# First batch's modulation rows by one broadcast matmul, with loads and side work in another order

### What does this kernel compute?

```python
mod = (_silu(c) @ wmod).reshape(8, 6, 1, -1)
sa, ca, ga, sb, cb, gb = (mod[:, 0], mod[:, 1], mod[:, 2], mod[:, 3], mod[:, 4], mod[:, 5])
ga = (2 * (ga >= 0) - 1) * jnp.maximum(jnp.abs(ga), 0.25)
gb = (2 * (gb >= 0) - 1) * jnp.maximum(jnp.abs(gb), 0.25)
h = _layernorm(x) * (1 + ca) + sa
x = x + ga * mamba_and_mlp(h)      # rmsnorm, in_proj, causal conv, scan over time, out_proj, MLP
h = _layernorm(x) * (1 + cb) + sb
x = x + gb * moe(h)                # top-1 of 16 experts, the 160 highest values of each expert
```

### What was edited?

Ahead of everything, one matmul with `silu(c)` of batch 0 repeated over 128 columns makes that batch's shift and scale rows on all partitions, and a second one adds 1 to the scale; chunk 0 reads them from PSUM instead of from the rows that return from DRAM. The modulation of all batches becomes a piece of side work on PE, ACT and DVE, with the rest of its weights in a load of its own. Loads are issued in another order. The scaling of the convolution taps goes from POOL to DVE, the negation of `A` from DVE to ACT, the diagonal matrices to a place of their own on POOL, and the constant -0.5 is written by POOL instead of loaded. Every place in `AT` is given anew.

```diff
-    "LN_V": (-99.0, -97.98, -97.96, -97.94, -94.96),
-    "LNA_V": (-98.46, -97.97, -97.95, -97.93, 26.41),
-    "DELTA_P": (-94.91, 9.0, 27.0, 45.52, 58.01),
-    "DU_P": (-95.6, 9.08, 28.78, 45.63, 60.53),
-    "R_VALUES_V": (79.57,),
-    "SQ_A": (-98.1, -97.97, -93.89, 8.03, 28.05),
-    "RMSA_A": (-98.06, -97.92, 1.53, 11.53, 29.53),
-    "HT_A": (-97.98, -95.74, 9.54, 28.0, 47.01),
-    "SILU1_A": (-97.95, 4.01, 20.61, 40.01, 52.01),
-    "SZ1_A": (-97.9, 5.22, 22.96, 40.09, 53.19),
-    "SOFT_A": (-96.28, 8.02, 27.67, 47.03, 59.0),
-    "GELU0_A": (24.01, 44.0, 55.6, 77.0, 79.05),
-    "TR_T": (-99.0, -97.92, 7.41, 24.03, 44.56),
-    "XM0_T": (-98.49, -97.91, 16.0, 33.0, 47.53),
-    "XM1_T": (-97.98, -96.4, 16.97, 35.06, 50.5),
-    "XP_T": (-97.95, 4.01, 20.01, 39.51, 51.49),
-    "UP2_T": (23.0, 41.03, 53.53, 76.0, 79.07),
-    "R_VAL_T": (79.12, 79.13, 79.16, 79.18, 79.23, 79.62),
-    "R_BEF_T": (79.17, 79.31, 84.83),
-    "RMS_P": (-98.09, -97.93, -49.54, 9.07, 28.14),
-    "BASE_S": (45.64, 61.68, 77.71, 96.71, 96.71),
-    "GATE_S": (4.9, 17.53, 30.6, 48.03, 64.63),
...
+    "LN_V": (-88.01, -44.06, -22.08, 4.24, 11.74),
+    "LNA_V": (-77.02, -33.07, -11.09, 9.24, 33.82),
+    "DELTA_P": (-66.03, 12.49, 26.653, 45.49, 60.245),
+    "DU_P": (-44.06, 13.49, 29.49, 45.735, 60.735),
+    "R_VALUES_V": (79.68,),
+    "SQ_A": (-81.55, -40.82, 3.49, 19.49, 35.327),
+    "RMSA_A": (-75.73, -11.74, 7.653, 28.163, 44.49),
+    "HT_A": (-69.91, -5.92, 12.327, 31.49, 47.588),
+    "SILU1_A": (-58.28, 5.653, 20.735, 38.49, 50.653),
+    "SZ1_A": (-35.01, 9.49, 22.653, 40.653, 52.653),
+    "SOFT_A": (-17.55, 12.653, 28.653, 47.784, 60.735),
+    "GELU0_A": (25.196, 44.163, 56.327, 75.196, 79.42),
+    "TR_T": (-83.78, -22.92, 9.49, 25.49, 46.49),
+    "XM0_T": (-76.18, -15.32, 15.735, 34.327, 47.56),
+    "XM1_T": (-68.57, -7.71, 16.49, 34.653, 47.84),
+    "XP_T": (-53.35, 3.49, 20.49, 39.653, 51.49),
+    "UP2_T": (23.163, 41.327, 54.588, 73.392, 79.314),
+    "R_VAL_T": (79.51, 79.588, 79.706, 79.745, 79.823, 79.862),
+    "R_BEF_T": (79.627, 79.784, 79.902),
+    "RMS_P": (-55.04, -22.08, 2.49, 19.49, 41.49),
+    "BASE_S": (52.49, 72.49, 79.327, 79.49, 79.817),
+    "GATE_S": (-33.07, 31.49, 33.49, 79.163, 79.653),
...
+    "MOD_A": (-93.18,),
+    "NEGA_A": (-87.36,),
+    "MOD_V": (-66.03,),
+    "TAPS_V": (-55.04,),
+    "MOD_T": (-91.39,),
+    "DIAG_P": (-77.02,),
...
+        silu_0 = sb("silu_0", [D, P])
...
+        mod_0 = ps[:, 4, 0:2 * D]
+        mod_ps = [ps[:, 3, :], ps[:, 5, :]]
...
-            sp.dma_start(w_mod[:], a["w_mod"]).then_inc(S["ld_mod"], 16)
+            sp.dma_start(w_mod[:, 0:2 * D], a["w_mod"][:, 0:2 * D]).then_inc(S["ld_mod"], 16)
             sp.dma_start(x[:, chunk(0), :], a["x"][:, chunk(0), :]).then_inc(S["ld_x"][0], 16)
-            sp.dma_start(consts[:], a["consts"]).then_inc(S["ld_const"], 16)
-            sp.dma_start(cols[:], a["cols"]).then_inc(S["ld_w"], 16)
-            sp.dma_start(chan[:], a["chan"]).then_inc(S["ld_w"], 16)
             sp.dma_start(w_in[:], a["w_in"]).then_inc(S["ld_conv"], 16)
             sp.dma_start(w_conv[:].rearrange("p s e -> p (s e)"), a["conv"].to_broadcast([D, TAPS * DI])
                          ).then_inc(S["ld_conv"], 16)
+            sp.dma_start(consts[:], a["consts"]).then_inc(S["ld_const"], 16)
+            sp.dma_start(cols[:], a["cols"]).then_inc(S["ld_w"], 16)
+            sp.dma_start(w_mod[:, 2 * D:], a["w_mod"][:, 2 * D:]).then_inc(S["ld_mod_rest"], 16)
+            sp.dma_start(chan[:], a["chan"]).then_inc(S["ld_w"], 16)
...
-            gp.wait_ge(S["ld_conv"], 32)
-            nc.gpsimd.tensor_tensor(w_conv[:], w_conv[:], w_in[:, 0:DI].unsqueeze(1).to_broadcast([D, TAPS, DI]), ALU.mult
-                                    ).then_inc(S["w_conv_ok"], 1)
-            gp.wait_ge(S["ld_const"], 16)
-            gp.wait_ge(S["ld_w"], 16 * 4)
-            for j in range(NH):
-                nc.gpsimd.tensor_tensor(diag_d[:, j, :], ident, chan[:, j, 2:3].to_broadcast([P, P]), ALU.mult
-                                        ).then_inc(S["diag_ok"], 1)
-            step(nc.gpsimd.tensor_copy(pay[:, :, 3 * D], token1))
+            step(nc.gpsimd.memset(half[:], -0.5))
+
+            def diagonals(k):
+                gp.wait_ge(S["ld_const"], 16)
+                gp.wait_ge(S["ld_w"], 16 * 4)
+                for j in range(NH):
+                    nc.gpsimd.tensor_tensor(diag_d[:, j, :], ident, chan[:, j, 2:3].to_broadcast([P, P]), ALU.mult
+                                            ).then_inc(S["diag_ok"], 1)
+                step(nc.gpsimd.tensor_copy(pay[:, :, 3 * D], token1))
...
+            nc.scalar.activation(silu_0[:], c_t[:, 0:1].to_broadcast([D, P]), ACT.Silu).then_inc(S["silu_0_ok"], 1)
             nc.scalar.activation(silu_c[:], c_t[:], ACT.Silu).then_inc(S["silu_c_ok"], 1)
-            act.wait_ge(S["mod_mm"], 2)
-            nc.scalar.activation(mod[:, 0:CH], side[0][0:NB, :], ACT.Copy).then_inc(S["mod_raw"], 1)
-            nc.scalar.activation(mod[:, CH:6 * D], side[1][0:NB, 0:6 * D - CH], ACT.Copy).then_inc(S["mod_raw"], 1)
-            use_table(EXP_LN)
-            act.wait_ge(S["ld_w"], 16 * 4)
-            act.wait_ge(S["ld_const"], 16)
-            nc.scalar.activation(neg_a[:], chan[:, :, 3:], ACT.Exp).then_inc(S["neg_a_raw"], 1)
+
+            def keep_modulation(k):
+                act.wait_ge(S["mod_mm"], 2)
+                nc.scalar.activation(mod[:, 0:CH], mod_ps[0][0:NB, :], ACT.Copy).then_inc(S["mod_raw"], 1)
+                nc.scalar.activation(mod[:, CH:6 * D], mod_ps[1][0:NB, 0:6 * D - CH], ACT.Copy).then_inc(S["mod_raw"], 1)
+
+            def negative_a(k):
+                use_table(EXP_LN)
+                act.wait_ge(S["ld_w"], 16 * 4)
+                nc.scalar.activation(neg_a[:], chan[:, :, 3:], ACT.Exp).then_inc(S["neg_a_raw"], 1)
+                act.wait_ge(S["neg_a_raw"], 1)
+                nc.scalar.activation(neg_a[:], neg_a[:], ACT.Copy, scale=-1.0).then_inc(S["neg_a_ok"], 1)
...
+            def modulation(k):
                 dve.wait_ge(S["mod_raw"], 2)
+                v.memset(ps[:, 0:4, :].rearrange("p k (b t) -> p (k b) t", t=T)[:, :, 0:1], 0.0).then_inc(S["decay_zeroed"], 1)
...
+                if k == 0:
+                    dve.wait_ge(S["mod_0_mm"], 1)
+                    step(v.tensor_tensor(hk, hk, mod_0[:, D:2 * D].unsqueeze(1).to_broadcast([P, TB, D]), ALU.mult))
+                    settle()
+                    v.tensor_tensor(hk, hk, mod_0[:, 0:D].unsqueeze(1).to_broadcast([P, TB, D]), ALU.add
+                                    ).then_inc(S["h_ok"], 1)
+                    return
...
+            def scale_taps(k):
+                dve.wait_ge(S["ld_conv"], 32)
+                v.tensor_tensor(w_conv[:], w_conv[:], w_in[:, 0:DI].unsqueeze(1).to_broadcast([D, TAPS, DI]), ALU.mult
+                                ).then_inc(S["w_conv_ok"], 1)
...
-            beside(-99, -98.5)
-            modulation()
-            dve.wait_ge(S["neg_a_raw"], 1)
-            v.tensor_scalar(neg_a[:], neg_a[:], -1.0, None, ALU.mult).then_inc(S["neg_a_ok"], 1)
-            beside(-98.5, 0)
+            beside(-99, 0)
...
-            pe.wait_ge(S["silu_c_ok"], 1)
-            mm(side[0][0:NB, :], silu_c[:], w_mod[:, 0:CH], start=True, stop=True).then_inc(S["mod_mm"], 1)
-            mm(side[1][0:NB, 0:6 * D - CH], silu_c[:], w_mod[:, CH:6 * D], start=True, stop=True
-               ).then_inc(S["mod_mm"], 1)
-            pe.wait_ge(S["ld_const"], 16)
+            pe.wait_ge(S["silu_0_ok"], 1)
+            pe.wait_ge(S["ones_ok"], 1)
+            mm(mod_0, silu_0[:], w_mod[:, 0:2 * D], start=True, stop=False, skip_group_check=True)
+            mm(mod_0[:, D:2 * D], ones[:], ones[:], start=False, stop=True, skip_group_check=True).then_inc(S["mod_0_mm"], 1)
+
+            def modulation(k):
+                pe.wait_ge(S["silu_c_ok"], 1)
+                pe.wait_ge(S["ld_mod_rest"], 16)
+                mm(mod_ps[0][0:NB, :], silu_c[:], w_mod[:, 0:CH], start=True, stop=True).then_inc(S["mod_mm"], 1)
+                mm(mod_ps[1][0:NB, 0:6 * D - CH], silu_c[:], w_mod[:, CH:6 * D], start=True, stop=True
+                   ).then_inc(S["mod_mm"], 1)
...
```

More of the change, by code:

```diff
@@ L63 @@
-    "R_VALUES_V": (79.57,),
[L64 to L68, removed]
-    "SQ_A": (-98.1, -97.97, -93.89, 8.03, 28.05),
-    "RMSA_A": (-98.06, -97.92, 1.53, 11.53, 29.53),
-    "HT_A": (-97.98, -95.74, 9.54, 28.0, 47.01),
-    "SILU0_A": (-97.96, 1.5, 20.0, 40.0, 52.0),
-    "SILU1_A": (-97.95, 4.01, 20.61, 40.01, 52.01),
-    "SZ0_A": (-97.94, 5.15, 22.02, 40.02, 52.12),
@@ L75 @@
-    "SZ1_A": (-97.9, 5.22, 22.96, 40.09, 53.19),
-    "DBC_A": (-97.94, 6.5, 23.37, 42.0, 54.01),
-    "DP0_A": (-97.9, 7.13, 26.6, 47.0, 57.1),
-    "DP1_A": (-97.42, 8.0, 26.74, 47.02, 59.0),
-    "SOFT_A": (-96.28, 8.02, 27.67, 47.03, 59.0),
-    "SQ2_A": (19.03, 36.03, 49.63, 69.0, 79.0),
-    "RMS2A_A": (21.0, 37.44, 51.06, 72.24, 79.02),
```

(136 more changed lines are left out.)

### Where does the old version spend its time?

How to read it: one execution, slowest core, us unless ns; L and a number is a source line. 1 busy time by engine, 2 the same in 40 slices (tenths; PEclk the granted TensorE clock), 3 DMA queues, 4 the chain that set the end, 5 groups by cost and what they waited for, 6 DMA issues and landing times. The chain is left out here.

```text
span 457.2 us, 4142 instructions
## 1 busy us (share of the span) xinstructions
PE 326.8 (71%) x1115; PEld 173.4 (38%) x1115; DVE 320.1 (70%) x496; ACT 226.2 (49%) x480; POOL 281.9 (62%) x220
## 2 busy tenths in 40 slices
PE   2277885699865787989678893887766788509760
PEld 0143331243332243335264361443244436208750
DVE  3555547597799899598489789897476799703450
ACT  3187996259754346674539954446514310103320
POOL 1436459698768989683789857876712115730575
PEclk9995985689995999899789987898895755558885
DMA  5824664887643535362524543154300083339011
GB/s 162 310 95 121 158 160 99 261 233 172 186 119 70 156 116 165 93 187 83 138 47 138 174 128 80 27 130 130 82 0 25 0 317 132 123 127 304 21 41 33
DMA packets 39640, 58.77 MB, mean 129 GB/s; under 512 B 3676, under 2 KB 24233, under 8 KB 39362
## 3 DMA queue, kind: packets, MB, share of 16 engines
q1 hardware_dynamic: 37954, 54.32, 42.1%
q0 software_dynamic: 1664, 4.20, 2.6%
HBM read 49.03 MB, written 9.74 MB: 129 GB/s over the span
## 5 line engine op out<-in xcount | busy, mean ns | idle before, releaser
L512 POOL TENSOR_TENSOR arena<-arena 128x1024 f32<-128x1024 f32 (+1 forms) x80 | 152.3, 1924 | 32.8 <-DMA arena<-bc_rows 23.6
L1255 PE MATMUL ps<-arena,consts 128*128 128x512 f32 x256 | 137.6, 674 | 19.3 <-DVE arena L912 19.3
L901 DVE TENSOR_TENSOR_SCAN ps<-ps,arena 128x1024 f32<-128x1024 f32 (+1 forms) x60 | 111.8, 1863 | 35.1 <-ACT ps L726 22.5
L726 ACT ACTIVATE ps<-arena,neg_a 128x510 f32<-128x510 f32 (+1 forms) x160 | 89.0, 588 | 6.8 <-DVE arena L901 6.8
L1255 PEld LDWEIGHTS ps<-arena,consts 128*128 128x128 f32 x256 | 51.8, 215 | 91.0 <-issue 52.2
L912 DVE TENSOR_TENSOR arena<-ps,arena 128x1024 f32<-128x1024 f32 (+1 forms) x60 | 60.6, 1011 | 7.6 <-PE ps L1255 2.7
L523 POOL TENSOR_TENSOR arena<-arena 128x1024 f32<-128x1024 f32 (+1 forms) x20 | 38.3, 1916 | 24.4 <-PE ps L1255 14.1
L589 ACT ACT_TABLE_LOAD x35 | 44.9, 1283 | 1.3 <-PEq L1462 0.7
L901 DVE TENSOR_TENSOR_SCAN arena<-ps,arena 128x1024 f32<-128x1024 f32 (+1 forms) x20 | 37.1, 1856 | 8.8 <-ACT ps L726 7.5
L1158 PE MATMUL ps<-h_t,w_conv 128*128 128x512 f32 (+7 forms) x80 | 34.0, 584 | 4.7 <-ACT h_t L628 3.8
L723 ACT ACTIVATE ps<-consts 128x4 f32<-128x4 f32 (+1 forms) x58 | 9.9, 171 | 53.4 <-DVE arena L912 52.5
(11 more groups left out here) (155 smaller groups left out, 460.9 us busy)
## 6 DMA issues: line engine op xcount, KB each, us to landing
arena<-bc_rows SPq DMA_DIRECT2D x48, 512.0 KB, 5.2
arena<-bc_rows SPq DMA_DIRECT2D x32, 256.0 KB, 5.1
arena<-in_w_e SPq DMA_DIRECT2D x2, 2048.0 KB, 9.9
xe_rows<-base SPq DMA_DIRECT2D x20, 192.5 KB, 6.2
arena<-xe_rows SPq DMA_DIRECT2D x5, 514.0 KB, 8.1
mod_b<-mod_rows SPq DMA_DIRECT2D x3, 768.0 KB, 7.3
arena<-xe_rows SPq DMA_DIRECT2D x5, 256.0 KB, 4.2
pay<-mod_rows SPq DMA_DIRECT2D x8, 128.0 KB, 7.6
```

What stands on the lines that cost most here:

```text
L512: nc.gpsimd.tensor_tensor(drive[:, k % DRIVES, 0:NH * w].rearrange("p (h t) -> p h t", h=NH), du[:, c % 2, :, 0:w], rows[:, k % ROWS, 0:1, ...
L726: nc.scalar.activation(to[:, :, 1:T], delta[:, c % 2, j, 0:w].rearrange("p (b t) -> p b t", t=T)[:, :, 1:T], ACT.Exp, scale=neg_a[:, j, n_ ...
L901: v.tensor_tensor_scan(to[:, 0:n], decay[k % 2][:, 0:n], drive[:, k % DRIVES, 0:n], 0.0, ALU.mult, ALU.add).then_inc(S["scanned"], 1)
L1255: ins = mm(ysum[:, a:a + CH], ident, src[:, a:a + CH], start=False, stop=(k % STEPS == STEPS - 1), skip_group_check=True)
```

### How long did it take before?

| | |
|---|---|
| time, median of 3 runs | 459.46 us (457.24 to 461.52) |
| time of the profiled execution | 459.01 us |
| its span | 457.2 us |
| busy PE / DVE / ACT / POOL | 326.8 / 320.1 / 226.2 / 281.9 us |
| 0 to 42 us: busy PE / DVE / ACT / POOL | 18.36 / 19.16 / 22.71 / 14.44 us |
| 240 to 310 us: busy PE / DVE / ACT / POOL | 55.22 / 63.01 / 44.91 / 54.04 us |
| step 0 begins (first scan) | 41.88 us |

### Did it help?

The edit saved 5.3% of the run time.

The changed kernel takes 433.71 us (median of 4 runs, 428.98 to 434.82), the kernel before 458.35 us beside it. The ratio is 0.9474 (95% interval 0.936 to 0.959): 24.6 us less, where 454.0 us was predicted with a range down to 446 us. The profiled execution took 434.37 us, with a span of 432.6 us. Its granted clock over the whole span was 0.846, against 0.82 before.

The account below looks back on a forecast made before the run. It took a serial chain ahead of step 0, DVE, POOL and PE taking turns in the loop, and sends waiting for ranks as bounds: 459.5 - 2 (start) - 2 (routing) - 1.5 (loop) = 454.0 us, range 446 to 463 us.

Parts of the forecast that it names:

- new places between step 0 and step 79: Loop: the 80 steps get new places without less work; 1.5 us gained, with a wide margin.
- The start: Ahead of step 0: chunk 0 skips the DRAM trip, squares start at 15.3 instead of 17.04 us; 2 us gained in all.
- the load of the other modulation weights: Ahead of step 0: this load, queued behind input projection and taps, was estimated at 9.7 us.
- The routing: Behind the loop: ranks of tiles 3 to 7 added up earlier save 3 us at most at the sends; 2 us counted.
- The way to the other side: Loop: moved pieces of chunks 1 and 3 stall each chunk by 2 us more, giving 465 us; chance of slower 0.19.

### Why was the prediction wrong?

**The main cause.** The kernel got faster because the side work meets the scan at other steps. With nothing but the new places between step 0 and step 79, and the start and the routing as before, the kernel took 437.7 us against 459.05 us, 21.3 us of the 24.6 (24.5 us by the ratio, 0.9466). With all the rest of the change and the old places in the loop it took 456.0 us, 3.0 us less. DVE's work in the loop stayed about the same (231.9 and 233.3 us busy) while the loop went from 292.9 to 274.1 us from first to last scan: idle time went, above all the waits of scans for decays that ACT made late (30 to 14 us). Ahead of such decays ACT stood in its list at side work, waiting for PE; these waits fell from 36 to 18 us. In two more traces with the new places in the loop they were 19 and 22 us, with the scans' waits for decays at 15 and 13 us, and in one more with the old places there, 35 and 25 us. The traces show these waits fall together; no run takes one of them away alone.

**The step that failed.** The prediction gave new places between step 0 and step 79 a gain of 1.5 us "with a wide margin", on the ground that the work stays the same. That term was 21 to 24.5 us. The work does stay about the same, but of the 293 us of the loop DVE, which does every scan, was idle for 61 us, and 20 us of this went. The waits by engine, over the stretch from first to last scan, show this idle time in the trace of before, 30 us of it waits for ACT's decays; the argument stopped at "no less work" and put no number on it, and the lower end of its range, 446 us, lay only 8 us below the forecast.

**The start.** It was predicted that chunk 0's rows would come earlier but that ACT would square them late, behind the exponential of A, at 15.3 us. They were squared at 14.04 us. The mechanism was right; the sum was off mainly by the load of the other modulation weights, which was put at 9.7 us and had landed by 8.73 us. The gain at the first scan was put at 2 us and was 3.8 us between the two traces. How much of it is the new start is not settled. With the old start the first scan came at 41.9 to 44.4 us in five traces, and at 39.4 to 42.8 us in three in which the first norms of chunks 2 to 4 had gone into the loop; with both it came at 38.1 and 38.3 us. With the new start and these norms put right ahead of step 0 it came at 45.2 us.

**The routing.** A gain of 2 us was predicted because ranks of tiles 3 to 7 are added up earlier. POOL did come to them sooner (48.1 us behind the last scan instead of 49.7), but the next group's ranks then were the later ones (58.1 instead of 57.9), and the last send ended 72.1 us behind the last scan in both kernels. With the old order put back the sends ended at 71.6 us, and the times (ratios 0.950 and 0.947) can't be told apart. So the 2 us of this term did not come. The 2.0 us by which the time behind the last scan was shorter lie after the sends, in experts and output, which the change does not touch; kernels with the same order there differ by as much (119.9 to 124.6 us).

**The way to the other side.** That pieces of chunks 1 and 3 would stall and cost 2 us a chunk was the rival at 465 us. Such losses exist, but only in part of a schedule: with the places of the pieces ahead of the scan alone the kernel took 465.2 us.

**What of the loop's places did it.** Shown is that neither half of them carries the gain: the pieces behind the scan alone gave 458.9 us, those ahead of it alone 465.2 us, both 437.7 us. In both halves alone ACT still waited 31 to 37 us for PE. The half behind the scan took 10 us of idle time from DVE in the loop, but 8 us came back as longer instructions (240.1 instead of 231.9 us busy), most of them ones with two SBUF inputs that now ran beside POOL. Two local stalls were undone by their own few places; each stretch got shorter by what was expected (3.9 us at steps 72 to 79, 5.2 us at steps 40 to 44), and the times hardly moved (457.8 and 457.6 us). Of the first, the interval leaves open whether none or all reached the time; of the second, at most 2.6 us did. Moving PE's gate transposes later without ACT's copy of them cost 19 us, as ACT then waited 28.8 us for them instead of 8.7 us. One visible collision between a moved and an unmoved piece was taken away and the loss stayed (467.6 against 465.2 us). Why the full set is 27 to 34 us better than its halves would add up to is not settled. That an unmoved partner piece holds up a moved one is shown once, by the late transposes, and was not enough to explain the front half's loss.

**The clock.** PE's mean granted clock in the loop rose from 0.87 to 0.93, and its busy time there fell by 6.7 us. It does not explain the main part: with only the pieces behind the scan moved it was 0.91, as with the full set of places (0.91), and these two executions took 458.4 and 445.0 us. A share of a few us is not excluded. The five executions with the full set of places alone took 433.8 and 434.8 us at a granted clock of 0.875 and 0.863 over the span, and 437.7 to 445.0 us at 0.843 to 0.845; no run separates the two. No engine was full in the loop before: PE was busy for 80% of it, DVE for 79%, POOL for 75%.

### What carries over to other kernels?

Before judging a reordering that leaves the work alone, add up the idle time of the engine that every step passes through over the stretch and what ended it: here 61 us of 293, of which 20 us went. It bounds what a better order can give as long as that engine's instructions keep their length, and says nothing on what a worse one can cost. In a pipeline of in-order engines move a piece together with those that feed it and read it, with places counted by how far each engine runs ahead; a single stall that is taken away may come back in the next stretch, so measure the whole and not the stretch. An earlier piece in a chain (here the ranks of one group) helps the end only if the next piece is not late in its turn.

### What did the hardware show?

Some DVE instructions took several times as long beside POOL. Four `tensor_scalar` from one SBUF tile of 128x128 took 1.12 us together at 341.74 us in the kernel before, where POOL was idle, and 3.13 us at 278.29 us, where POOL multiplied for 2.4 us of it. With the places ahead of the scan and chunk 1's gate logits moved they took 4.07 us (227.96 to 232.03 us), and POOL was inside its 128x1024 multiplications until 231.43 us:

```profile
224.48 6.95 POOL L512 TENSOR_TENSOR arena<-arena 128x1024 f32<-128x1024 f32 x3
```

The Trainium skill, in "GPSIMD Engine Reference", under Specifications, states that POOL shares its SBUF interfaces with VectorE, with contention for DVE instructions in a 2-port mode or with two SBUF inputs. The rows agree for two SBUF inputs: in the kernel with only the places ahead of the scan moved, a multiplication of 128x512 took 0.69 us alone and 2.45 us beside POOL. Whether the `tensor_scalar`, with one tensor as input, ran in such a mode, no row shows. The scans of 128x1024, which read a PSUM bank and one SBUF tile, took 2.3 us on average in every trace looked at.
